# The fold of an attention layer as twelve packed matmul passes, with later loads and a new score order

## The diff under test

The fold's two groups of 80 rows (each four heads of 18 rows, a row of sums and one more) are packed anew. One array, of the first 80 rows, 40 rows of the second group and the row of the bias (121 rows), is multiplied in nine passes, one for each tap. The other 40 rows are loaded three times, each time shifted by one column, into 120 rows, and are multiplied in three passes, one for each tap row. So 18 passes of four matmuls become 12, in four equal parts. The loads of one fold are 22 transfers in place of 10, and those of the weights 2 in place of 3. They are issued in the second quarter of the odd step in place of its start; `normalise` stands behind the fourth `values` of the odd step in place of the third. `p2` goes ahead of `p1` in one half of every tile in place of every other tile. One `high_part` moves from tile 20 to 21, and TensorE's loop has its head at another slot.

```diff
+ODD = NR // 2
+WIDE_K, TALL_K = NR + ODD + 1, 3 * ODD
+PLANE = (2 * ROWS + 2) * PAD
-FOLDS = (0, 5, 10, 14, 18)
+FOLDS = (0, 3, 6, 9, 12)
...
-        OPc = sb("OPc", [FR, 2, 2 * ROWS + 2, PAD])
-        Rb = sb("Rb", [NR, 2, 2 * ROWS + 2, PAD])
+        OPc = sb("OPc", [WIDE_K, 2, 2 * ROWS + 2, PAD])
+        Rb = sb("Rb", [NR + ODD, 2, 2 * ROWS + 2, PAD])
...
-                sp.dma_start(OPc[0:NR, :, :, :], o_pad[(p // PAIRS) % 2, 0:NR, :, rows, :]).then_inc(post_in, 16)
-                sp.dma_start(OPc[NR:FR, :, :, :], o_pad[(p // PAIRS) % 2, NR:FR, :, rows, :]).then_inc(post_in, 16)
-                for h in range(HEADS // 2):
-                    sp.dma_start(Rb[HR * h:HR * h + HR, :, :, :],
-                                 rden_pad[(p // PAIRS) % 2, h:h + 1, :, rows, :]
-                                 .to_broadcast([HR, 2, 2 * ROWS + 2, PAD])).then_inc(post_in, 16)
+                flat = row * PAD
+                o_img, r_img = o_pad[(p // PAIRS) % 2], rden_pad[(p // PAIRS) % 2]
+                sp.dma_start(OPc[0:NR, 0, :, :], o_img[0:NR, 0, rows, :]).then_inc(post_in, 16)
+                sp.dma_start(OPc[NR:NR + ODD, 0, :, :], o_img[0:ODD, 1, rows, :]).then_inc(post_in, 16)
+                sp.dma_start(OPc[NR + ODD:WIDE_K, 0, :, :], o_img[NR:FR, 0, rows, :]).then_inc(post_in, 16)
+                for h in range(6):
+                    sp.dma_start(Rb[HR * h:HR * h + HR, 0, :, :],
+                                 r_img[h % 4:h % 4 + 1, h // 4, rows, :]
+                                 .to_broadcast([HR, 2 * ROWS + 2, PAD])).then_inc(post_in, 16)
+                for jj in range(TAPS):
+                    shift = TAPS - 1 - jj
+                    n = PLANE - shift
+                    sp.dma_start(OPc[ODD * jj:ODD * jj + ODD, 1, :, :].rearrange("p y x -> p (y x)")[:, 0:n],
+                                 o_img[ODD:NR, 1, :, :].rearrange("p y x -> p (y x)")[:, bass.ds(flat + shift, n)]
+                                 ).then_inc(post_in, 16)
+                    for h in range(2):
+                        to = ODD * jj + HR * h
+                        sp.dma_start(Rb[to:to + HR, 1, :, :].rearrange("p y x -> p (y x)")[:, 0:n],
+                                     r_img[h + 2:h + 3, 1, :, :].rearrange("p y x -> p (y x)")
+                                     [:, bass.ds(flat + shift, n)].to_broadcast([HR, n])).then_inc(post_in, 16)
...
-                sp.dma_start(wes[0:NR, :], we[L, 0:NR, :]).then_inc(we_in, 16)
-                sp.dma_start(wes[NR:FR, 0:9 * C], be_all[L]).then_inc(we_in, 16)
-                sp.dma_start(wes[NR:FR, 9 * C:18 * C], we[L, NR:FR, 9 * C:18 * C]).then_inc(we_in, 16)
+                sp.dma_start(wes[0:TALL_K, 0:12 * C], wp[L]).then_inc(we_in, 16)
+                sp.dma_start(wes[NR + ODD:WIDE_K, 0:9 * C], be_all[L]).then_inc(we_in, 16)
...
-                if post and par == 1:
-                    load_fold(p + 1)
-                    load_we(p + 1)
                 for s in range(SPLIT):
+                    if post and par == 1 and s == 1:
+                        load_fold(p + 1)
+                        load_we(p + 1)
...
-                for tap in range(FOLDS[part], FOLDS[part + 1]):
-                    a, i, jj = tap // 9, tap % 9 // 3, tap % 3
+                for k in range(FOLDS[part], FOLDS[part + 1]):
+                    i, x = (k // 3, 2 - k % 3) if k < 9 else (k - 9, 0)
+                    a, rows = (0, WIDE_K) if k < 9 else (1, TALL_K)
                     for j in range(4):
                         y = 4 * j + 2 - i
-                        last = mm(aux[0][32 * j:32 * j + 32, 0:4 * IMG], wes[:, tap * 32:(tap + 1) * 32],
-                                  OPc[:, a, y:y + 4, 2 - jj:2 - jj + IMG], start=(tap == 0), stop=(tap == 17))
+                        last = mm(aux[0][32 * j:32 * j + 32, 0:4 * IMG], wes[0:rows, k * C:k * C + C],
+                                  OPc[0:rows, a, y:y + 4, x:x + IMG], start=(k == 0), stop=(k == 11))
...
-                            behind = half == 1 and i % 2 == 1
+                            behind = half == i % 2
...
-            steps(pe, step, slot=186)
+            steps(pe, step, slot=78)
...
-                            if q in (14, 18, 20):
-                                high_part(g, (14, 18, 20).index(q))
+                            if q in (14, 18, 21):
+                                high_part(g, (14, 18, 21).index(q))
...
                 for a in range(2):
                     for y in range(0, 2 * ROWS + 2, 6):
-                        last = pool.tensor_tensor(OPc[0:NR, a, y:y + 6, :], OPc[0:NR, a, y:y + 6, :],
-                                                  Rb[:, a, y:y + 6, :], ALU.mult)
+                        at = slice(0, PAD if a == 0 else IMG)
+                        last = pool.tensor_tensor(OPc[0:NR + ODD, a, y:y + 6, at], OPc[0:NR + ODD, a, y:y + 6, at],
+                                                  Rb[:, a, y:y + 6, at], ALU.mult)
...
                 values(n, 2)
-                if post and par == 1:
-                    normalise(p + 1)
                 if pre:
                     low_parts(pool, g, 0)
                 if last == 0:
                     pool.memset(Vflat[0:TQ, EVEN:EVEN + PAD * IMG], 0.0).then_inc(u_clear, 1)
                 values(n, 3)
+                if post and par == 1:
+                    normalise(p + 1)
```

More of the change, by code:

```diff
@@ L102, in link, with preact_block @@
         self.eng.wait_ge(self.sem, self.base + self.n)
-def preact_block(nc, LAYERS, B, x, ln_g, ln_b, wr, br, wqkv, we, conv_w, conv_b,
+def preact_block(nc, LAYERS, B, x, ln_g, ln_b, wr, br, wqkv, we, wp, conv_w, conv_b,
                  w1, b1, w2, b2, bias, k, out):
@@ L160, in preact_block @@
         bes = sb("bes", [32, 9 * C])
-        wes = sb("wes", [FR, 2 * 9 * 32])
+        wes = sb("wes", [WIDE_K, 2 * 9 * 32])
         imgA = sb("imgA", [P, 2 * BANK])
@@ L396, in _ @@
                              .rearrange("p (a m) -> p a m", a=2), wqkv[L]).then_inc(wload, 16)
-                sp.dma_start(wes[:, :], we[L]).then_inc(wload, 16)
+                sp.dma_start(wes[0:FR, :], we[L]).then_inc(wload, 16)
                 sp.dma_start(col[0:EK, 0:2], br[L]).then_inc(wload, 16)
@@ L606, in step @@
                     if post and par == 0 and s == 1:
-                        sp.wait_ge(post_in, START + 160 * (p + 1))
+                        sp.wait_ge(post_in, START + 352 * (p + 1))
                         sp.nop(nofuse=True)
@@ L751, in _ @@
                     last = mm(misc[0:32, P:P + 9 * C], bv[:, a:a + 1].to_broadcast([FR, 32]),
-                              wes[:, a * 9 * C:(a + 1) * 9 * C], start=(a == 0), stop=(a == 1))
+                              wes[0:FR, a * 9 * C:(a + 1) * 9 * C], start=(a == 0), stop=(a == 1))
                 last.then_inc(wprep_pe, 1)
@@ L829, in fold @@
                 if part == 0:
-                    pe.wait_ge(we_in, START + 48 * loads)
+                    pe.wait_ge(we_in, START + 32 * loads)
                     pe.wait_ge(norm_done, START + p + 1)
@@ L1537, in covered @@
             def covered(p):
-                pool.wait_ge(post_in, START + 160 * (p + 1))
+                pool.wait_ge(post_in, START + 352 * (p + 1))
                 pool.wait_ge(new_ready, START + p)
@@ L1640, in host_layouts @@
     two_rows = lambda w: w.reshape(2, EK, -1).transpose(1, 0, 2)
-    wr, br, wqkv, we = [], [], [], []
+    wr, br, wqkv, we, wp = [], [], [], [], []
     for i in (1, 2, 3):
@@ L1656, in host_layouts @@
                   .transpose(1, 0, 2).reshape(FR, 2 * 9 * C))
-    L["wr"], L["br"], L["wqkv"], L["we"] = (np.stack(v) for v in (wr, br, wqkv, we))
+        rows = rows.reshape(2, NR, 9 * C)
+        wide = np.concatenate([rows[0], rows[1, 0:ODD]])
+        tall = rows[1, ODD:NR].reshape(ODD, TAPS, TAPS, C).transpose(2, 0, 1, 3).reshape(TALL_K, TAPS * C)
+        wp.append(np.concatenate([wide, tall], axis=1))
+    L["wr"], L["br"], L["wqkv"], L["we"], L["wp"] = (np.stack(v) for v in (wr, br, wqkv, we, wp))
     L["conv_w"] = f["L0_conv_conv_w"].transpose(3, 1, 2, 0).reshape(TQ, 3 * 32)
```

## What the kernel has to compute

```python
def fold(cols):                                  # (b, 288, 4096) -> (b, 32, 64, 64)
    y = cols.reshape(b, C, K, K, H, W)
    out = jnp.zeros((b, C, H + 2, W + 2), cols.dtype)
    for i in range(K):
        for j in range(K):
            out = out.at[:, :, i:i + H, j:j + W].add(y[:, :, i, j])
    return out[:, :, 1:-1, 1:-1]
...
    xr = einsum('bdn,ed->ben', x, wr) + br;  qkv = xr.T @ wqkv.T         # 8 heads of 18, 4096 tokens
    attn = softmax(einsum('bhsnd,bhsmd->bhsnm', q, k) * SCALE)           # in 4 quarters of 1024 tokens
    o = einsum('bhsnm,bhsmd->bhsnd', attn, v)
    return einsum('ben,fe->bfn', o, we) + be                             # 288 rows from 144
...
for wr, br, wqkv, we, be in three_rounds:
    cols = unfold(t)
    cols = emha(layernorm_cols(cols), wr, br, wqkv, we, be) + cols
    t = fold(cols)
x = x + groupnorm(x) + elu(conv3x3(t))           # layer 0
x = x + dynamic_conv(groupnorm(x))               # layer 1
```

## Baseline

| what | value |
|---|---|
| time, median of 3 runs | 7468.15 us (7467.2 to 7474.56) |
| the profiled execution | 7464.74 us, span 7462.7 us |
| mean granted TensorE clock | 0.986 of full speed |
| TensorE matmul busy | 7168.5 us (96%) |
| VectorE, ScalarE, GpSimd busy | 64%, 53%, 20% |
| TensorE on the chain that ended last | 93% |
| score L877, wsum L888, two L869, fold L838 on that chain | 20%, 20%, 18%, 5% |

### Its profile

One profiled execution on the slowest core, in us unless ns is written; L12 is line 12 of the kernel. 1 busy time (PEld: TensorE's weight loads), 2 busy tenths in 40 slices (PEclk: granted clock), 3 DMA queues, 4 the chain that ended last, 5 costly groups with the idle time before them and its releaser, 6 DMA issues.

```text
span 7462.7 us, 194810 instructions
## 1 busy us (share of the span) xinstructions
PE 7168.5 (96%) x55664; PEld 3250.6 (44%) x55664; DVE 4798.9 (64%) x9715; ACT 3937.6 (53%) x7471; POOL 1477.7 (20%) x1750
## 2 busy tenths in 40 slices
PE   2799989999999999999999999999999999899999
PEld 1544434444444444444444444444444433343333
DVE  3477767777777777777777777777777777222222
ACT  0146656666666666666666666666666666300000
POOL 0311112222222222222222222222222201110000
PEclk9889999999999999999999999999999999999999
DMA  3122223232323222232323232323232222321100
GB/s 76 57 60 65 67 59 84 73 84 71 84 74 82 74 80 78 74 84 69 85 72 84 69 84 72 84 75 84 72 84 73 77 56 70 61 43 19 33 18 5
DMA packets 531131, 506.13 MB, mean 68 GB/s; under 512 B 294804, under 2 KB 412255, under 8 KB 529786
## 3 DMA queue, kind: packets, MB, share of 16 engines
q1 hardware_dynamic: 530154, 493.82, 25.5%
HBM read 352.98 MB, written 138.28 MB: 66 GB/s over the span
## 4 chain that ended last, share of the span: by engine, by line
PE 93%; DVE 3%; issue 2%; DMA 1%; SPq 1%; ACT 1%; POOL 0%; DVEq 0%; ACTq 0%; POOLq 0%
PE score L877 20%; PE wsum L888 20%; PE two L869 18%; PE score L1048 9%; PE aux L800 7%; PE aux L838 5%; PE aux L821 4%; PE aux L768 2%; PE two L1034 1%; DVE mxs L1347 1%; PE two L1057 1%; PE aux L778 1%; PE aux L810 1%; PE wsum L1041 1%; PE two L731 0%
## 5 line engine op out<-in xcount | busy, mean ns | idle before, releaser
L1347 DVE TENSOR_REDUCE mxs<-two 128x1 f32<-128x512 f32 x6144 | 4016.1, 684 | 1603.5 <-PE two L869 1489.8
L1127 ACT ACTIVATE Pt<-score 128x512 f32<-128x512 f32 x6144 | 3520.5, 597 | 1990.0 <-PE score L877 1933.6
L877 PE MATMUL score<-Q,K 111*128 111x512 bf16 x6144 | 2358.6, 384 | 24.0 <-ACT Pt L1127 17.7
L869 PE MATMUL two<-K,Q 108*128 108x512 bf16 x6144 | 2209.1, 383 | 38.9 <-DVE mxs L1347 28.3
L888 PE MATMUL wsum<-Pt,Vh 128*32 128x256 f32 x24576 | 1649.1, 386 | 0.1
L877 PEld LDWEIGHTS score<-Q,K 111*128 111x128 bf16 x6144 | 591.6, 96 | 1528.9 <-ACT Pt L1127 1170.2
L888 PEld LDWEIGHTS wsum<-Pt,Vh 128*32 128x32 f32 x24576 | 642.0, 109 | 775.1 <-issue 367.4
L869 PEld LDWEIGHTS two<-K,Q 108*128 108x128 bf16 x6144 | 623.7, 102 | 658.2 <-DVE mxs L1347 256.1
L1534 POOL COPY Vh<-Vall 128x144 f32 (+1 forms) x384 | 117.9, 307 | 3076.4 <-PE wsum L888 3072.8
L1048 PE MATMUL score<-Vall,w2s 96*128 (+1 forms) x1536 | 674.9, 596 | 0.0
L1481 DVE TENSOR_TENSOR Pt<-score,D 128x512 f32<-128x512 f32 x256 | 177.0, 691 | 675.5 <-PE score L1048 643.1
(11 more groups left out here) (143 smaller groups left out, 3776.5 us busy)
## 6 DMA issues: line engine op xcount, KB each, us to landing
qkp<-parts SPq DMA_DIRECT2D x192, 384.0 KB, 3.5
wc<-wc_all SPq DMA_DIRECT2D x87, 486.0 KB, 4.0
Q<-qkp SPq DMA_DIRECT2D x384, 108.0 KB
K<-qkp SPq DMA_DIRECT2D x384, 108.0 KB
OPc<-o_pad SPq DMA_DIRECT2D x48, 742.5 KB
Rb<-rden_pad SPq DMA_DIRECT2D x192, 185.6 KB
o_pad<-On SPq DMA_DIRECT2D x1536, 20.6 KB
Q<-qkp SPq DMA_DIRECT2D x384, 72.0 KB
```

Of the source, the lines that this page charges most:

```text
L869: mm(p1_bank(k, par, alone), Q6[0:PROD, par, tile], K6[0:PROD, par, s * SPAN + i * BANK:s * SPAN + (i + 1) * BANK], start=True, stop=True) ...
L877: mm(score[i][:, :], K6[:, par, tile], Q6[:, par, s * SPAN + i * BANK:s * SPAN + (i + 1) * BANK], start=True, stop=True).then_inc(p2_ready, 1)
L1127: act.activation(Pt[:, kt % 4, i * BANK:(i + 1) * BANK], score[i][:, :], ACT.Exp, scale=SCALE).then_inc(exp_done, 1)
L1347: dve.tensor_reduce(mxs[:, s // 2, i, (s % 2) * 8 + q:(s % 2) * 8 + q + 1], p1_bank(2 * (8 * s + q) + i, par, alone), AX_X, ALU.max).then_ ...
```

## Expected

The prediction took TensorE to bound the kernel where the fold acts. Fewer passes save 141 us, against some 8 us at the first fold and 10 to 15 us of waits, giving 7345 us, range 7285 to 7410.

## On the chip

Run time went down by 2.3%.

The kernel after takes 7295.46 us (median of 4 runs, 7290.62 to 7299.96) against 7467.67 us of the kernel before beside it: a ratio of 0.9769, 95% interval 0.9752 to 0.9786, or 172 us less. The forecast was 7345 us.

The account below looks back on a forecast made before the run.

Parts of the forecast that it names:

- TensorE bounds the kernel where the fold acts: At the fold: TensorE busy 96% of the span with 93% of the last-ending chain, so removed columns shorten the chain.
- six passes fewer save 141 us: In the 48 folds: 0.49 us a pass, the same over 121 rows as 81, saving 2.9 us a fold.
- The first fold waits some 8 us longer: At the first fold, where TensorE already waits 25.3 us: more transfers ahead of it cost some 8 us.
- waits beside the shorter parts cost 10 to 15 us: Beside the fold's parts: waits on maxima and exponentials grow as the parts get shorter, 10 to 15 us.
- The score order counts as nothing: In the score matmuls: the order changes only every other tile, so nothing, within 30 us either way.
- The loop slot counts as nothing: At the head of TensorE's loop: the new slot was counted as nothing.
- The loads' new place is off the path: Loads from about 3687, landing near 3708, normalise done by 3715; GpSimd's sums end some 2 us later, the next fold unharmed.
- The way to a slower kernel that the forecast named: Loads landing ten microseconds later hold TensorE some 4 us in 43 turns, 172 us: about 7507 us; chance of slower 0.08.
- the main sum: For the whole kernel: 141 us saved, against some 8 us at the first fold and 10 to 15 us of waits.

## Review

### Why the prediction was right in its direction and short in its size

The main cause: two gains add up, and two moves keep the first of them. Fewer fold passes, with the loads, normalise, the high part and the slot moved too, take the kernel from 7462.9 to 7356.3 us when the score order stays old, 107 us. The score order is worth the rest: 65 us by itself in the kernel before, 61 us when it is taken out of the kernel after. Without the later loads and the new slot the packing gains almost nothing: with the packing alone the kernel took 7450.6 us, 11 us less than before. The costs of the two old places do not add: in the kernel after they are 92 to 100 us for the loads and 77 us for the slot, and with both places old, and the old order, some 95 of the 107 us are lost.

*TensorE bounds the kernel where the fold acts, and six passes fewer save 141 us.* Right in kind. The fold's busy time fell by 132.9 us, since a pass cost 0.50 us (289.3 us over 48 folds and 12 passes) and not 0.49; a matmul over 121 rows lasted 383 ns, as over 81.

*The first fold waits some 8 us longer, and waits beside the shorter parts cost 10 to 15 us.* The first was 3.9 us (25.3 to 29.2). The second depends on the score order. In the 37 turns behind the first fold, with the old order on both sides, the quarter of the fold fell by 2.41 us on the mean (21.34 to 18.93) where the fold's records lost 2.74 us, so 0.33 us was given back in each, 12 us, within the forecast 10 to 15. With the new order on both sides it fell by 2.20 us (21.20 to 18.99) of 2.85 us: 0.65 us in each, 24 us. Of these some 6 us, at the first part of the fold, are VectorE: with the new order TensorE's waits for the row maxima come to 27.7 us in 69 waits with the old fold and to 33.8 us in 103 with the new. The rest is not traced. In the kernel after its first row maximum behind the turn of the loop starts late, and TensorE waits for it (timeline, all engines):

```profile
3646.82 1.49 PE L857 MATMUL aux<-OPc,wes 121*32 121x256 f32 x24
...
3648.03 0.69 DVE L1367 TENSOR_REDUCE mxs<-two 128x1 f32<-128x512 f32 x1 [2.70 <-issue]
...
3648.78 0.39 PE L888 MATMUL two<-K,Q 108*128 108x512 bf16 x1 [0.15 <-DVE mxs L1367]
```

In the kernel with the old fold and the new order VectorE stands as long, but the fold covers it (timeline, all engines):

```profile
3694.74 2.91 PE L838 MATMUL aux<-OPc,wes 81*32 81x256 f32 x40
...
3695.89 0.69 DVE L1347 TENSOR_REDUCE mxs<-two 128x1 f32<-128x512 f32 x1 [2.63 <-issue]
```

The shorter first part uncovers a wait of VectorE that was there with the old fold too.

*The score order counts as nothing, within 30 us either way.* This is the step that failed, and why the point lay 50 us too high. The forecast argued from the small number of tiles that change, every other one. The matmul rows of the kernel before would have seemed to bear it out, with 24.0 and 38.9 us of idle time:

```profile
L877 PE MATMUL score<-Q,K 111*128 111x512 bf16 x6144 | 2358.6, 384 | 24.0 <-ACT Pt L1127 17.7
L869 PE MATMUL two<-K,Q 108*128 108x512 bf16 x6144 | 2209.1, 383 | 38.9 <-DVE mxs L1347 28.3
```

Their idle time can't show it: records of 0.38 us that start 0.22 us apart cover a wait of 0.1 us. The weight loads' waits and the distance from start to start show it: 0.34 us to 0.23 us in every two tiles, 0.45 us in a plain quarter. With the order changed alone the kernel took 7396.6 us, 65 us less.

*The loop slot counts as nothing.* This failed too, though the change had already paid for it. With the old slot put back alone the kernel took 7372.4 us, 77 us more: TensorE waits at each turn of the loop (1.86 us in the one at 3810 us), which alone is 66 us (the odd step's last quarter takes 14.80 us in place of 13.07, 38 times); after 17 of 37 turns the next matmuls run at a granted clock of 0.50, the lower of its two levels (1.2 GHz). With the new slot the matmuls on either side of the turn follow each other without a gap. The profile counts 522 instruction packets on queue 8 with the old slot and 484 with the new one, 38 fewer, as many as the loop has turns. The Trainium skill, page "Runtime: NRT & Kernel Launch", section "Instruction fetch mechanics", says that a taken branch to a target outside what has been fetched makes the engine wait for a fetch; the trace agrees, with that packet and that wait. It is not the packet alone, though: the kernel before has 525 packets and its odd step ends without a wait, 13.52 us as in the even step. The times of the packets fit a late one. The last packet that starts over a microsecond ahead of a turn's first score matmul starts 2.8 to 3.3 us ahead of it in the 37 turns with the old slot put back, 4.4 to 6.8 us ahead in the kernel before and 7.0 to 9.1 us ahead in the kernel after. That is read from the traces; no run moved the packet alone.

*The loads' new place is off the path, since it leaves room.* Right for what was done: issue came 23.1 us into the step and normalise ended 46.5 us into it, against about 22 and 50 forecast from a step that starts at 3664.9 us. GpSimd's sums ended 56.8 us into the step, against 56.9 before, and not 2 us later. But the forecast looked for the danger only in late data. The danger was at the old place: with only the issue put back there the kernel took 7395.1 us, 100 us more, as 22 issues ahead of the stores of the outputs made ScalarE wait 105.9 us for them, and TensorE 20.4 us for another transfer behind the same issues, `Q<-cT`, an operand of the scores. The kernel before, with 10 issues at that place, has no such wait. The way to a slower kernel that the forecast named, data that land late and hold the next fold, did not occur; its 7507 us also left out the 10 to 15 us that the main sum counts.

In sum: 141, less 8 and some 12, was 121 us of fold; measured 107 us. The measured terms with the old order (131.6 us of records, less 3.6 and 12) give 116; the other 9 us are not traced. The order's 61 to 65 us, left out, less the 14 us by which the fold fell short, make up the 50 us between 7345 and 7295 us. The move of one high part from tile 20 to 21 was not tried alone. With the old order the third quarters took 15.64 and 15.24 us with it at 20, and 15.63 and 15.24 us at 21, so the 107 us owe it nothing that shows there. With the new order they took 15.80 and 15.40 us, and 15.62 and 15.23 us, so some 13 us of the order's 61 may hang on it.

One warning on the reading: TensorE's share of busy time is 95% with the packing alone (span 7452.1 us) and 96% in the kernel after (7295.5 us). The Trainium skill, page "Perfetto Trace Analysis", in the note at its head, calls matmul busy time a bad measure of how close a kernel is to its limit, because matmuls are pipelined; the two numbers agree with that. The share of the weight loads, one of the two measures that the note names in its place, is 43% in both profiles and does not tell them apart either; the length of a quarter from start to start does.

### What to carry to other kernels

Before a stage is made shorter, list what it covers: stores that wait in the same issue queue, the turn of a loop, another engine's late start; the saving arrives only where each of them still fits, so price a change with its issue order and loop placement, and not by the engine time alone. Where matmuls are pipelined, look for the cost of an order of work in start-to-start distances and in what the weight loads wait for, not in the idle time of the matmul row. A change in many parts is best read by each part alone and each part taken out: here the parts alone gave 11 and 65 us, and the whole 172.

### What the hardware showed that was not expected

- With the old slot put back, a wait of 1.86 us of TensorE at a turn of the loop was followed by matmuls 0.43 us apart: the granted clock is 0.50 in the row from 3812.1 to 3814.8 us, and 1.00 in one from 3815.6 to 3818.0 us. After 20 of the 37 such waits (start to start 1.1 to 2.4 us) the clock stayed at 1.00.
- VectorE stands up to 2.7 us at the turns of its own loop for nothing that the profile shows, with the old and with the new fold (93.7 us in 38 waits, 100.8 us in 39, both with the new order). With the old fold TensorE's first part lasts 2.91 us there and covers it; with the new one it lasts 1.49 us and does not.
- From the first issue of the 22 loads to the end of the last takes SyncE 11 us (3731.9 to 3742.9), 0.5 us for each. With their place in SyncE's order changed alone, and the same 541.68 MB moved, the kernel took 100 us more.
